# An attention and mixture-of-experts kernel on one core: when the expert weights are loaded, where the last queue scatters stand, and which engines close

## The diff under test

The gate and up load moves from iteration 14 to the start, behind the input on SP's queue. The down load is cut into four parts of two experts each, issued at the end of iterations 4 to 7. ScalarE's wait counts five loads. In the expert stretch the scatters of batches 13, 14 and 15, which stood in four blocks one after the other each, stand in about every second block (3, 5, 7, 10; 12, 14, 16, 18; 20, 22, 24, 26), and the steps that feed them move: GpSimd's `odds(14)` from 7 to 8, `result_rows(15)` from 14 to 15, `second_root(15)` from 5 to 4, ScalarE's `queue_rows(15)` from 10 to 13, VectorE's `shares` and `weights` of batch 14 from 8 to 10 and of 15 from 14 to 18. In the close the first sum of the odd chunks is made by TensorE (two products with the identity, added in a PSUM bank), VectorE takes the products from there, writes them to the second buffer and adds the residual itself; GpSimd has no part in it. VectorE's wait for `x2_ready` was GpSimd's.

```diff
+        SUMS = {1: FA, 3: FB, 5: BK, 7: OB}
 # SP, start
             for n in range(1, 4):
                 sp.dma_start(xs[:, 8 * n:8 * n + 8, :], xv[:, 8 * n:8 * n + 8, :]).then_inc(s["x_in"], DMA)
+            sp.dma_start(gu[:, :], gup).then_inc(s["w_in"], DMA)
             sp.wait_ge(s["mrow_ready"], 1)
             sp.dma_start(modrow, mrow[:, :]).then_inc(s["modrow_out"], DMA)
 # SP, emit
-                if i == B - 2:
-                    sp.dma_start(gu[:, :], gup).then_inc(s["w_in"], DMA)
-                    sp.dma_start(dn[:, :], down).then_inc(s["w_in"], DMA)
+                if 4 <= i < 8:
+                    part = slice((i - 4) * (E // 4) * (3 * D), (i - 3) * (E // 4) * (3 * D))
+                    sp.dma_start(dn[:, part], down[:, part]).then_inc(s["w_in"], DMA)
 # TensorE, behind the blocks
+            need(pe, s["y_ready"], NBLK)
+            for n, bank in SUMS.items():
+                pe.wait_ge(s[f"yin{n}"], 2 * DMA)
+                for k in range(2):
+                    last = mm(bank[:, :], ident, ybuf[k][:, n * TCH * D:(n + 1) * TCH * D],
+                              start=(k == 0), stop=(k == 1))
+                last.then_inc(s["sum0"], 1)
 # ScalarE
-                    act.wait_ge(s["w_in"], 2 * DMA)
+                    act.wait_ge(s["w_in"], 5 * DMA)
-                if n == 10:
+                if n == 13:
                     queue_rows(15)
 # VectorE, last_batches
-                if n == 8:
-                    shares(14)
-                    weights(14)
                 if n == 10:
                     choose(15)
+                    shares(14)
+                    weights(14)
-                if n == 14:
-                    shares(15)
-                    weights(15)
+                if n == 18:
+                    shares(15)
+                    weights(15)
 # VectorE, close
+            dve.wait_ge(s["x2_ready"], B)
             for n in range(NCH):
-                dve.wait_ge(s[f"yin{n}"], 2 * DMA)
                 c0, c1 = n * TCH * D, (n + 1) * TCH * D
-                tt(ybuf[0][:, c0:c1], ybuf[0][:, c0:c1], ybuf[1][:, c0:c1], ALU.add).then_inc(s["sum1"], 1)
-                dve.wait_ge(s["sum1"], n + 1)
+                if n in SUMS:
+                    dve.wait_ge(s["sum0"], n // 2 + 1)
+                    both = SUMS[n][:, :]
+                else:
+                    dve.wait_ge(s[f"yin{n}"], 2 * DMA)
+                    tt(ybuf[0][:, c0:c1], ybuf[0][:, c0:c1], ybuf[1][:, c0:c1], ALU.add).then_inc(s["sum1"], 1)
+                    dve.wait_ge(s["sum1"], n // 2 + 1)
+                    both = ybuf[0][:, c0:c1]
                 for m in range(bch):
-                    y = ybuf[0][:, c0 + m * T * D:c0 + (m + 1) * T * D].rearrange("p (t d) -> p t d", d=D)
-                    last = tt(y, y, gba[:, n * bch + m:n * bch + m + 1, :].to_broadcast([P, T, D]), ALU.mult)
+                    part = slice(m * T * D, (m + 1) * T * D)
+                    last = tt(ybuf[1][:, c0:c1][:, part].rearrange("p (t d) -> p t d", d=D),
+                              both[:, part].rearrange("p (t d) -> p t d", d=D),
+                              gba[:, n * bch + m:n * bch + m + 1, :].to_broadcast([P, T, D]), ALU.mult)
                 last.then_inc(s["sum2"], 1)
+                dve.wait_ge(s["sum2"], n + 1)
+                tt(xall[:, c0:c1], xall[:, c0:c1], ybuf[1][:, c0:c1], ALU.add).then_inc(s["sum3"], 1)
 # GpSimd
-                if n == 5:
+                if n == 4:
                     second_root(15)
-                if 3 <= n <= 6:
-                    send(13, n - 3)
+                if n == 3:
+                    send(13, 0)
+                if n == 5:
+                    send(13, 1)
                 if n == 7:
+                    send(13, 2)
+                if n == 8:
                     odds(14)
-                if n == 8:
                     result_rows(14)
-                if 9 <= n <= 12:
-                    send(14, n - 9)
+                if n == 10:
+                    send(13, 3)
+                if n in (12, 14, 16, 18):
+                    send(14, (n - 12) // 2)
                 if n == 13:
                     odds(15)
-                if n == 14:
+                if n == 15:
                     result_rows(15)
-                if 15 <= n <= 18:
-                    send(15, n - 15)
+                if n in (20, 22, 24, 26):
+                    send(15, (n - 20) // 2)
-            pool.wait_ge(s["x2_ready"], B)
-            for n in range(NCH):
-                pool.wait_ge(s["sum2"], n + 1)
-                c0, c1 = n * TCH * D, (n + 1) * TCH * D
-                G.tensor_tensor(xall[:, c0:c1], xall[:, c0:c1], ybuf[0][:, c0:c1], ALU.add).then_inc(s["sum3"], 1)
```

More of the change, by code:

```diff
@@ L273, in adaln_kernel @@
         GUB, XP, YP = (SC[:, 0:2, :], SC[:, 2:4, :]), FA, OB
+        SUMS = {1: FA, 3: FB, 5: BK, 7: OB}
         names2 = """table_step table_ready pad_ready padded z_wgu wgu_ready gba_in xt_done xts_ready gu_done
             sg_ready hid_ready y_done y_ready yin0 yin1 yin2 yin3 yin4 yin5 yin6 yin7
-            sum1 sum2 sum3 out_done""".split()
+            sum0 sum1 sum2 sum3 out_done""".split()
         s.update({n: sem(n) for n in names2})
```

## The program it belongs to

```python
mod = (silu(c) @ wmod).reshape(16, 6, 1, 128)      # shifts, scales and gates of both halves
h = layernorm(x) * (1 + ca) + sa
x = x + ga * attention(h)                          # latent q and kv, rope, clip, causal softmax, W_O
h = layernorm(x) * (1 + cb) + sb
x = x + gb * ffn(h)

# ffn(h)
normed = rmsnorm(h) * norm_weight
probs = softmax(normed @ router.T)
top2, idx = top_k(probs, 2);  top2 /= sum(top2)
for e in range(8):
    g, u = split(normed @ gate_up[e].T)            # 352 and 352
    out += combine[..., e] * ((silu(g) * u) @ down[e].T)
return h + alpha * out
```

## The kernel as it stood

| | us |
|---|---|
| median of 3 runs | 440.87 |
| lowest, highest | 439.86, 446.14 |
| the profiled execution | 441.77 |
| its span in the profile | 440.0 |

### One profiled run, no edit

One profiled execution on the slowest core, in us unless ns is written; L12 is line 12 of the kernel. 1 busy time (PEld: TensorE's weight loads), 2 busy tenths in 40 slices (PEclk: granted clock), 3 DMA queues, 4 the chain that ended last, 5 costly groups with the idle time before them and its releaser, 6 DMA issues.

```text
span 440.0 us, 12051 instructions
## 1 busy us (share of the span) xinstructions
PE 356.0 (81%) x3935; PEld 294.8 (67%) x3935; DVE 304.6 (69%) x1013; ACT 267.6 (61%) x464; POOL 237.5 (54%) x309
## 2 busy tenths in 40 slices
PE   3718889999998987989873998979999999998000
PEld 1415567766666764766552898979999999998000
DVE  2414899999889786899792886665555555554293
ACT  2225789998888885888673666635666656663000
POOL 3010243887677665687664377776444444444263
PEclk9976999999999997999896899989999999999555
DMA  8365665666666665666695212233462122210593
GB/s 265 89 142 143 159 156 141 155 159 149 174 167 169 163 148 125 167 160 172 159 337 177 71 57 61 80 90 99 84 125 78 57 60 67 58 39 31 157 303 114
DMA packets 56029, 58.36 MB, mean 133 GB/s; under 512 B 7167, under 2 KB 50176, under 8 KB 55712
## 3 DMA queue, kind: packets, MB, share of 16 engines
q1 hardware_dynamic: 51648, 49.09, 44.0%
q0 software_dynamic: 4320, 8.50, 5.5%
HBM read 33.76 MB, written 24.26 MB: 132 GB/s over the span
## 4 chain that ended last, share of the span: by engine, by line
PE 37%; SPq 34%; DMA 17%; DVE 4%; issue 4%; POOL 2%; ACT 0%; POOLq 0%; ACTq 0%; DVEq 0%
PE SC L650 21%; PE OB L662 10%; SPq L357 9%; DMA qdram<-rope 9%; SPq L337 7%; SPq L367 7%; SPq L352 5%; DMA dn<-down 4%; SPq L360 3%; DVE pt L1315 2%; PE FA L566 2%; DMA kdram<-rope 2%; DMA wm<-wmod 1%; SPq L347 1%; DMA pt<-ydram 1%
## 5 line engine op out<-in xcount | busy, mean ns | idle before, releaser
L718 ACT ACTIVATE pt<-SC 128x1536 f32<-128x1536 f32 x64 | 92.8, 1451 | 34.5 <-PE SC L480 34.5
L650 PE MATMUL SC<-xTs,wgu 128*128 128x128 f32 x852 | 108.6, 278 | 0.0
L1438 POOL DMA_INDIRECT ydram<-ysb,xb x71 | 69.4, 978 | 66.3 <-DVE ysb L1225 57.6
L650 PEld LDWEIGHTS SC<-xTs,wgu 128*128 128x128 f32 x852 | 102.2, 195 | 0.2 <-issue 0.2
L1403 POOL DMA_INDIRECT queue<-pl,dest x64 | 77.1, 1204 | 24.6 <-POOL pl L1393 12.4
L946 DVE SCALAR_TENSOR_TENSOR pt<-pt,cst 128x1024 f32<-128x1024 f32 x64 | 77.8, 1216 | 13.9 <-ACT pt L718 13.7
L480 PE MATMUL SC<-stq,stk 24*128 24x256 f32 (+1 forms) x1024 | 63.0, 362 | 25.8 <-DMA stq<-qdram 21.0
L480 PEld LDWEIGHTS SC<-stq,stk 24*128 24x128 f32 x1024 | 48.6, 194 | 41.0 <-DMA stq<-qdram 23.7
L787 ACT ACTIVATE sg<-SC 128x384 f32<-128x384 f32 x71 | 34.8, 491 | 58.9 <-PE SC L650 58.6
L779 ACT ACTIVATE wgu<-gu,ws 128x704 f32 x71 | 62.6, 882 | 7.0 <-issue 6.9
L662 PE MATMUL OB<-dn,hidT 128*128 x426 | 60.3, 279 | 3.1 <-DVE ysb L1225 3.1
(11 more groups left out here) (155 smaller groups left out, 517.6 us busy)
## 6 DMA issues: line engine op xcount, KB each, us to landing
stk<-kdram SPq DMA_DIRECT2D x64, 96.0 KB
stq<-qdram SPq DMA_DIRECT2D x64, 96.0 KB
xb<-queue SPq DMA_DIRECT2D x71, 65.5 KB, 2.0
kdram<-rope SPq DMA_DIRECT2D x32, 128.0 KB
qdram<-rope SPq DMA_DIRECT2D x32, 128.0 KB, 3.0
pt<-ydram SPq DMA_DIRECT2D x16, 256.0 KB, 5.1
bc<-modrow SPq DMA_DIRECT2D x16, 192.0 KB
gu<-gup SPq DMA_DIRECT2D x1, 2816.0 KB, 12.8
```

What stands on the lines that cost most here:

```text
L650: last = mm(GUB[b % 2][:, n, c * P:(c + 1) * P], wgu[:, b % 2, n, c * P:(c + 1) * P], xTs[:, b % DEEP, :], start=True, stop=True)
L718: af(pt[:, j, :, 0:S + P], SC[:, :, 0:S + P], ACT.Exp, scale=SCALE).then_inc(s["exp_done"], 1)
L1438: G.indirect_dma_start(ydram, bass.IndirectOffsetOnAxis(xb[:, slot(b), D + 1:D + 2].bitcast(u32), 0), ysb[:, slot(b), :], None, bounds_che ...
```

## Forecast, written ahead of the run

It took TensorE's waits as the bound: SP's ordered queue, the seam's weight load, GpSimd's backlog, the close. Terms +3.4 + 2.0 - 6.9 - 6.1 - 1.2 = -8.8 took the median 440.87 to 432.1, say 432; range 428 to 438.5.

## Measured

Change in run time: -3.1%.

The changed kernel takes **429.91 us** (median of 4 runs, 427.62 to 430.95) against 441.65 for the kernel before, run beside it (4 runs, 439.86 to 446.14): ratio 0.969 with a 95% interval of 0.964 to 0.974 (the two medians by themselves give 0.973, inside it). On another chip it came again to 431.14 against 445.57, 0.969 (0.962 to 0.975). The prediction was 432.0, range 428 to 438.5; 0.42 had been put on faster by more than 2%, 0.54 on a change within 2%. The profiled execution took 430.95, its span is 429.1 against 440.0.

What follows compares the result with a forecast made beforehand.

Steps and rivals of the forecast that it cites:

- The start: Gate and up load ahead of the modulation rows: first key store at about 21.6 instead of 18.27, costing 3.4 us.
- Rival B: At the start, modulation rows are not held back by the load: front costs 0, 428.7 us; chance 0.14.
- rival A: At the front and in iterations 4 to 7, the added loads eat the gain: 444.5 us; chance 0.08.
- The down parts: Down load in four parts in iterations 4 to 7: 0.5 us each for SP's issue, costing 2.0 us.
- its first step: At the start, the first scores wait for the key store's round trip, so all that follows moves by 3.4 us.
- the prediction's own signs: Among them, in attention: stack landings in iterations 5 to 8 no later than the start's shift plus 2 us.
- The seam: Between attention and experts: ScalarE's wait for weights goes, gathered rows are late next, TensorE's clock stays full; gains 6.9 us.
- Rival D: At the seam, early scatters land as late as before, loads still go out near 236.8: 435.9 us; chance 0.10.
- The loop: Expert loop: scatters in every second block and the odds waited for later end three long intervals; gains 6.1 us.
- the 0.4 for copies behind a late scatter: Expert loop: ScalarE's row copies of batch 15 at block 13, behind a late GpSimd scatter, charged 0.4 us.
- rival C: Expert loop: the stall moves to ScalarE's copies or VectorE's shares, one of 3.6 us stays: 435.6 us; chance 0.18.
- The close: Closing pass: without GpSimd's sum, VectorE adds it and TensorE forms four of eight first sums; gains 1.2 us.

Runs made afterwards that it cites:

- e1: The kernel before with only the weight loads moved (gate and up to the front, down in four parts): 441.15 us, ratio 0.995 to the kernel before.
- e2: The kernel before with only the expert loop's new places of scatters, odds, shares and weights: 435.0 us, ratio 0.985 to the kernel before.
- e3: The kernel before with only the new closing pass: 439.98 us, ratio 0.992 to the kernel before.
- e4: The changed kernel with the down load whole in iteration 14 again, gate and up still in front: 430.3 us, ratio 0.972 to the kernel before.
- f2: The changed kernel with the gate and up load back in iteration 14, down parts left in iterations 4 to 7: 429.8 us, ratio 0.965 to the kernel before.
- f3: f2 with eleven unread products of 512 columns on TensorE ahead of the close: 428.59 us, ratio 0.961 to the kernel before.
- e6: The changed kernel with a one-column GpSimd memset behind the last sum: 434.0 us, ratio 0.982 to the kernel before.
- e7: The changed kernel with eleven unread products of 512 columns on TensorE before the close: 433.21 us, ratio 0.980 to the kernel before.
- e8: The changed kernel with VectorE's shares and weights of batches 14 and 15 back at blocks 8 and 14: 432.26 us, ratio 0.975 to the kernel before.
- f0: The changed kernel itself, run again in the third group: 431.14 us, ratio 0.969 to the kernel before.
- e5: The changed kernel with three of eight experts' gate and up weights in front, the rest in iterations 0 to 3: 431.2 us, ratio 0.972 to the kernel before.
- f1: The changed kernel with the gate and up load issued first of all on ScalarE's queue: 435.42 us, ratio 0.980 to the kernel before.

## Looking back

### Why the prediction was right

Its time held, 2.1 above the measured, and the change was -8.8 forecast against -10.9 in the profiles. The terms held less evenly than the sum, and that their misses cancelled in part is luck: 2.8 gained at the end of the program, which was no term, and 1.3 more than forecast in the seam and the loop stand against 1.4 more lost in the start and attention and 1.0 less gained in the close.

**The start** was right in mechanism and 0.6 too dear. The load ended at 20.8 where 20.2 was forecast, but the key store followed it by 0.2 instead of 1.4, since the rows landed right behind the load. Rival B (rows not held back) is refuted by the wait of 3.1, rival A by the e1 time and by 423 GB/s where it needed under 275.

**The down parts** were the term least borne out. The stretch from the first key store to the last normed copy grew by 3.97 where 2.0 were predicted, but the runs don't let the parts have it:

| kernels | loads moved | first key store to iteration 3 | iterations 3 to 8 | first store to last normed copy |
|---|---|---|---|---|
| before, e2, e3 | none | 58.0 to 59.2 | 63.4 to 64.0 | 211.9 to 216.5 |
| e4 | gate/up in front | 58.9 | 65.9 | 215.0 |
| f2, f3 | down parts | 59.6 to 60.0 | 65.9 to 66.5 | 218.3, 218.4 |
| after, e1, e6, e7, e8, f0 | both | 58.8 to 60.2 | 64.6 to 67.3 | 216.4 to 217.8 |
| e5 | both, gate/up in parts | 60.9 | 67.5 | 219.4 |
| f1 | both, gate/up by ScalarE | 59.4 | 65.2 | 213.8 |

Between iterations 3 and 8 every kernel with a moved load needs 1 to 4 us more than the mean of the three without (63.7), some 2 as a rule. SP's own issue of the four parts, in the changed kernel, is near the 0.5 each of the forecast (least, median and most in ns, then the first and the last start in us):

```profile
L386 SPq DMA_DIRECT2D dn<-down x4: 588/591/599, 102.5 to 141.4; - x4
```

That makes 2.4 us of SP's time. Yet e4 issues no part there and needs as long: SP waits 4.4 for query stores to land, against 0.5 after the change and 1.7 before. So the parts aren't shown to be the cause. That the load in front isn't it either rests on f2 and f3 alone, whose landmarks weigh less. TensorE's low clock doesn't explain it: the mean granted clock from 20 to 230 us was 0.97 in e3 and 0.93 in e2, whose last column is 216.5 and 211.9. The cause stays open.

Kernels with the same attention code differ by 4.6 over the whole stretch, and f1, whose front was 4.2 later than f0's, ended attention at the same time. For the prediction it means that a shift at the start isn't simply carried to the end, as its first step had it. The chain along GpSimd fits that, but it isn't tested, and in e7, with the same attention code, the chain runs along SP (29%). One of the prediction's own signs failed here: it allowed iterations 5 to 8 the shift at the start plus 2, and the key store of iteration 8 comes 5.91 later than before, against 2.79 for the first.

**The seam** was right: ScalarE's wait went and the gathered rows are late next. The last early scatter lands 2.71 after its issue, inside the 2 to 4 assumed, the loads go out 3.80 after it, and TensorE's clock is full from 228 us through the experts. Rival D, scatters as late as before, is refuted by that 3.80 against 8.09. e1 shows the other side: taken with what attention loses, the loads are worth about 1 us in the profile.

**The loop** was right, -6.73 against -6.1; the 0.4 for copies behind a late scatter didn't come, nor rival C's stall: the one gap left is the old 3.02.

**The close** went as predicted in its parts: TensorE's first pair 3.75 against 3.64, VectorE's pairs 0.75 to 0.76. The gain was 0.24 in this profile, where TensorE could start on chunk 1 only 3.56 after the first sum; the forecast had taken 2.14 from the earlier trace rows. Over all profiles it is about 1.3 (19.92 to 18.58) against 1.2. The Trainium skill's page "SBUF — State Buffer", section "SBUF: two separate sides", lets VectorE and GpSimd hold one pair of ports exclusively; the fall from 1.70 to 0.76 without GpSimd's sum agrees.

**What the prediction lacked** is the end of the program: 2.8 us, because GpSimd no longer works last. The profile had it in SP's 2.9 us of waiting after the last sum, a view that the prediction didn't read. Against it stand the 1.4 that the start and attention together lost beyond the forecast.

### What to carry to other kernels

Ask who works last: moving the final small operation off GpSimd gained more here than the shorter pass that it was part of. When a producer on a slow engine is waited for, space its other work and also ask for its result later; here the later asking gave 2.8 of the 6.7 us and the rest of the new order 3.9. A weight load moved away from a stall is only worth the stall less what it delays in its new place, so measure the two together.

### What the runs showed of the hardware

A GpSimd instruction of 0.10 us at the end of the program lengthened SP's wait for the other engines behind the last sum from 0.2 to 2.6 us. Eleven products of 512 columns ahead of the close left TensorE's next pair at 1.99 instead of 3.75. A load of 2.88 MB issued beside the first input loads raised the landing of a 384 KB transfer from 5.4 to 12.6 us. One and the same attention code took 211.9 to 216.5 us from profile to profile, so a single profile doesn't settle a term of 2 us there.
